# Order of work at the group borders and in the set-up of a mixer kernel: the first decay matmul ahead of transposes and scores, and the decay chain in one piece on VectorE

### What is the reference?

```python
hbc = silu(conv1d_4_taps(proj_xBC) + conv_b)            # x, B, C
dt = softplus(dt_proj + dt_bias);  Abar = dt * -exp(A_log)
A_cs = cumsum(Abar, -1)
scores = C @ B^T                                         # per group
Y = (scores * exp(segsum(Abar))) @ (x * dt) + D * x      # whole sequence at once gives the same sum
g = Y * silu(gate);  g *= rsqrt(mean(g*g) + EPS);  out = (g * norm_weight) @ W_out
...
x = layernorm(x + out);  x = layernorm(x + experts(x))
```

### What does the change do?

Two parts. At the borders of groups 1 to 7, `open_group` now issues the last gate unit and the first differences before the two transposes and the scores; at group 0 the differences come between the transposes and the scores. A wait of the first differences for the middle taps of that group goes with it, as they share banks with units 10 and 11. In the set-up, VectorE runs the taps of units 0 to 3, then the decay chain in one piece, then the taps of units 4 to 11, with the copy of dt and two small operations (which stood ahead of the first taps) before unit 11; ScalarE's order of group 0's units, gates and silus, and with it TensorE's, is changed to fit.

```diff
-SQ_STEPS, MAX_STEPS, DT_STEPS, SIM_STEPS, CS_STEPS = 3, 4, 5, 8, 24
+SQ_STEPS, MAX_STEPS, DT_STEPS, CS_STEPS, SIM_STEPS = 3, 4, 5, 21, 24
+TAPS_AHEAD = 4
...
-FIRST_ACT = [("u", 0), ("u", 1), ("u", 2), ("u", 3), ("g", 0), ("g", 1), ("u", 4), ("s", 0), ("u", 5), ("g", 2),
-             ("u", 6), ("s", 1), ("g", 3), ("u", 7), ("g", 4), ("u", 8), ("s", 2), ("u", 9), ("g", 5), ("u", 10),
-             ("s", 3), ("g", 6), ("u", 11), ("g", 7), ("s", 4), ("s", 5)]
+FIRST_ACT = [("u", 0), ("u", 1), ("u", 2), ("u", 3), ("g", 0), ("g", 1), ("u", 4), ("g", 2), ("u", 5), ("g", 3),
+             ("u", 6), ("s", 0), ("u", 7), ("s", 1), ("g", 4), ("g", 5), ("g", 6), ("g", 7), ("u", 8), ("u", 9), ("s", 2),
+             ("u", 10), ("s", 3), ("u", 11), ("s", 4), ("s", 5)]
...
                 b, p = q // PAIRS, q % PAIRS
+                if q == 0:
+                    pe.wait_ge(mid_taps, CONV_U * (g + 1))
...
             def open_group(g, k):
 
-                turn(g, k, 0, 0)
-                turn(g, k, 0, 1)
-                if not (isinstance(g, int) and g == 0):
+                if isinstance(g, int) and g == 0:
+                    turn(g, k, 0, 0)
+                    turn(g, k, 0, 1)
+                    differences(g, 0)
+                else:
                     unit(g, UNITS - 1)
+                    differences(g, 0)
+                    turn(g, k, 0, 0)
+                    turn(g, k, 0, 1)
                 scores(g, k, 0)
-                differences(g, 0)
...
-            chain(dve.tensor_scalar(sig[:, :], sig[:, :], 1.0, None, ALU.add))
-            chain(dve.reciprocal(sig[:, :], sig[:, :]))
-            dve.wait_ge(dt_ps, 2)
-            chain(dve.tensor_copy(small[:, 20, :], yps[1][0:BATCH, 0:EXPERTS]))
-            assert steps[0] == SIM_STEPS
...
-            for u in range(CONV_U):
+            for u in range(TAPS_AHEAD):
                 taps(0, 0, u)
-                for i in (2 * u, 2 * u + 1):
-                    if i < PIECES:
-                        cs_piece(i)
-                if 2 * u == PIECES + 1:
-                    assert steps[0] == CS_STEPS, steps[0]
+            for i in range(PIECES):
+                cs_piece(i)
+            assert steps[0] == CS_STEPS, steps[0]
+            for u in range(TAPS_AHEAD, CONV_U):
+                taps(0, 0, u)
+                if u == CONV_U - 2:
                     dve.wait_ge(dt_ps, 3)
                     counted(dve.tensor_copy(dt_tok[:, :, :].rearrange("p (s t) h -> p t s h", s=2),
                                             yps[0][:, :].rearrange("p (t s h) -> p t s h", t=NTT // 2, s=2)))
+                    counted(dve.tensor_scalar(sig[:, :], sig[:, :], 1.0, None, ALU.add))
+                    counted(dve.tensor_copy(small[:, 20, :], yps[1][0:BATCH, 0:EXPERTS]))
+            assert steps[0] == SIM_STEPS, steps[0]
+            dve.wait_ge(v_step, steps[0])
+            chain(dve.reciprocal(sig[:, :], sig[:, :]))
             dve.wait_ge(v_step, steps[0])
             dve.wait_ge(consts, CONSTS)
             open_group(0)
```

### What does the profiler show before the change?

One profiled execution on the slowest core, in us unless ns is written; L12 is line 12 of the kernel. 1 busy time (PEld: TensorE's weight loads), 2 busy tenths in 40 slices (PEclk: granted clock), 3 DMA queues, 4 the chain that ended last, 5 costly groups with the idle time before them and its releaser, 6 DMA issues.

```text
span 680.0 us, 10811 instructions
## 1 busy us (share of the span) xinstructions
PE 612.9 (90%) x3500; PEld 432.3 (64%) x3500; DVE 464.9 (68%) x761; ACT 396.5 (58%) x532; POOL 408.6 (60%) x273
## 2 busy tenths in 40 slices
PE   3888899998998899998998989998999899898966
PEld 1665567855785567855686557854786567665735
DVE  6896985299715976299725985299727985388535
ACT  4877546675476636676466646676467545634312
POOL 7268987378661976468761987368673976113401
PEclk9998999999998989999999999999999999999959
DMA  7220300020000300011000300021001004700001
GB/s 265 101 63 4 111 3 3 1 91 24 3 1 6 111 3 3 0 54 63 3 1 6 111 3 3 0 68 48 3 1 34 2 3 100 150 5 1 1 1 62
DMA packets 12696, 25.81 MB, mean 38 GB/s; under 512 B 6164, under 2 KB 9620, under 8 KB 11360
## 3 DMA queue, kind: packets, MB, share of 16 engines
q1 hardware_dynamic: 12352, 23.77, 11.5%
q10 hardware_dynamic: 288, 1.31, 0.5%
HBM read 22.21 MB, written 2.03 MB: 36 GB/s over the span
## 4 chain that ended last, share of the span: by engine, by line
PE 55%; DVE 28%; issue 9%; ACT 3%; POOL 2%; DMA 1%; DVEq 1%; SPq 0%; ACTq 0%; POOLq 0%
PE proj L461 17%; PE misc L552 15%; DVE mix_all L1053 8%; DVE conv L1024 7%; DVE y_all L1062 4%; PE lmat L461 4%; PE yps L523 4%; DVE xdt L1039 3%; PE yps L518 3%; PE misc L477 2%; PE proj L584 2%; PE lmat L502 2%; DVE score L1044 1%; DMA conv<-xT 1%; PE misc L533 1%
## 5 line engine op out<-in xcount | busy, mean ns | idle before, releaser
L1416 POOL TENSOR_TENSOR conv<-conv,shifted 128x506 f32<-128x506 f32 x96 | 159.9, 1669 | 119.8 <-DVE conv L1024 119.6
L1053 DVE TENSOR_TENSOR mix_all<-mix_all,score 128x768 f32<-128x768 f32 x112 | 135.0, 1205 | 54.1 <-ACT mix_all L881 53.4
L461 PE MATMUL proj<-x_hi,w_hi 128*128 128x512 f32 x264 | 117.0, 443 | 19.9 <-DVE conv L1024 17.8
L881 ACT ACTIVATE mix_all<-lmat 128x768 f32<-128x768 f32 x112 | 90.4, 807 | 65.4 <-PE lmat L504 64.9
L552 PE MATMUL misc<-wo_nw,y_all 128*128 128x256 f32 x448 | 106.1, 388 | 9.4 <-DVE score L1044 9.4
L1024 DVE SCALAR_TENSOR_TENSOR conv<-proj,taps,conv 128x510 f32<-128x510 f32 (+1 forms) x152 | 112.6, 741 | 2.7
L461 PE MATMUL proj<-x_hi,w_lo 128*128 128x512 f32 x264 | 104.5, 396 | 0.0
L837 ACT ACTIVATE conv<-proj,taps 128x512 f32<-128x512 f32 x76 | 59.2, 779 | 77.5 <-PE proj L461 77.3
L461 PE MATMUL proj<-x_lo,w_hi 128*128 128x512 f32 x264 | 103.9, 393 | 0.0
L552 PEld LDWEIGHTS misc<-wo_nw,y_all 128*128 128x128 f32 x448 | 84.5, 192 | 26.7 <-DVE score L1044 12.6
L1424 POOL TENSOR_TENSOR y_all<-y_all,gate 128x1024 f32<-128x1024 f32 x31 | 73.4, 2366 | 38.6 <-DVE y_all L1062 38.6
(11 more groups left out here) (207 smaller groups left out, 974.0 us busy)
## 6 DMA issues: line engine op xcount, KB each, us to landing
w_raw<-w_in SPq DMA_DIRECT2D x7, 1280.0 KB, 5.5
wo_raw<-w_out SPq DMA_DIRECT2D x8, 512.0 KB, 5.8
conv<-w_v SPq DMA_DIRECT2D x4, 512.0 KB, 8.3
w_raw<-w_o SPq DMA_DIRECT2D x4, 512.0 KB, 16.1
w_raw<-w_in ACTq DMA_DIRECT2D x2, 640.0 KB, 7.4
conv<-xT SPq DMA_DIRECT2D x2, 512.0 KB, 7.7
acc<-x_rows SPq DMA_DIRECT2D x1, 1024.0 KB, 7.3
cs_l<-cs_l_dram SPq DMA_DIRECT2D x64, 9.0 KB
```

The source lines that it names most:

```text
L461: mm = pe.matmul(unit_bank(n, u), lhsT=w[:, j, k, :], rhs=x[:, k, half * HALF:(half + 1) * HALF], start=(i == 0), stop=(i == len(parts) - 1))
L881: act.activation(mix_all[:, q % MIXES, :], pair, ACT.Exp, scale=-1.0).then_inc(exp_done, 1)
L1053: dve.tensor_tensor(mix[q % MIXES][:, :, :, :], mix[q % MIXES][:, :, :, :], score[b % 2][:, :].rearrange("p (c l) -> p c l", c=3).unsqueez ...
L1416: pool.tensor_tensor(dst, dst, src, ALU.add).then_inc(conv_done, 1)
```

### How fast was the old version?

| | |
|---|---|
| time, median of 3 runs | 686.92 us (682.62 to 687.13) |
| the profiled execution | 681.71 us, span 680.0 us |
| busy: TensorE / VectorE / ScalarE / GpSimd | 90% / 68% / 58% / 60% |
| mean granted TensorE clock | 0.98 |
| chain that ended last | TensorE 55%, VectorE 28%, issue 9%, ScalarE 3% |

### Faster or slower?

Slower: a run takes 0.87% more time than it did.

The change makes the kernel 0.87% slower: 690.51 us (median of 14 runs, 687.66 to 693.45) against 684.44 us (14 runs, 682.62 to 687.81), ratio 1.0087 with a 95% interval of 1.0067 to 1.0107. The prediction was 686 us within 1%, against the 686.92 us measured before at that time: a change of about -1 us. The change measured is +6.1 us.

The account below looks back on a forecast made before the run. The prediction took VectorE as the limit in the set-up and TensorE's idle time as the cost at borders. Its terms, -1 us (set-up) and +1.2 us (borders), gave near 687, a little less at best; forecast 686 us, within 1%.

Parts of the forecast that it names:

- a loss of about 0.2 us at each of seven borders: Borders of groups 1 to 7: TensorE idles about 0.6 us where it idled 0.43, 1.2 us lost in all.
- The bank wait: At each border the scores wait for VectorE to empty the first transpose's bank; TensorE idles about 0.6 us.
- the earlier first exponential buys nothing: At borders: first exponential some 1.3 us earlier, no further gain, as the second product still waits for the second exponential.
- a gain of about 1 us: Set-up: taps start nearly 2 us earlier, the last end about 1 us earlier; the whole kernel gains about 1 us.
- its wait of 1.65 us: Set-up: VectorE's 1.65 us wait for a small matmul before its first taps goes, its copy now behind unit 10.
- the whole kernel moves ahead: From the set-up on: group 1's weight split and first unit hang on ScalarE's chain, so everything comes about 1 us earlier.
- The rival of 692 us: Unbroken decay chain starves TensorE for 8 us, its clock falls, borders lose 0.6 us each without regaining 0.43; no chance given.

### Why was the prediction wrong?

**The main cause of the loss is a wait put right ahead of a loop jump on TensorE, with a lower granted clock behind it.** The change moves the last gate unit ahead of the two transposes. That unit had filled the time in which VectorE empties the first transpose's bank for the scores; now the scores wait 0.46 us for it. With the new order only where groups 2, 4 and 6 open the kernel took 690.47 us against 683.79 (ratio 1.0099), all of the loss; with it only where groups 1, 3, 5 and 7 open it took 683.20 against 683.97 (ratio 0.9981). The loop holds two groups, so groups 2 and 4 open right at its jump back. Eight traces (of the two kernels and six variants) show two jumps each. Behind the jump TensorE was idle for 1.7 to 2.5 us (mean 2.1) in the eight cases with the wait hidden, and for 2.6 to 3.3 us (mean 2.9) in the eight with it exposed, plus the wait of 0.46 us itself. How much of the loss is the jumps' own and how much group 6's comes from these traces and not from timed runs.

That the wait is the cause, and not the early differences, is shown from three sides. With only groups 1, 3, 5 and 7 in the new order the first exponential comes as early as in the change, and nothing is lost (683.20 us). With the differences early but the transposes still ahead of the gate unit the kernel took 684.68 us (ratio 1.0001); the first exponential was at most 0.42 us earlier there, so this is the weaker test. With the gate unit first but the differences last it took 690.38 us (ratio 1.0104); here part of the loss is that the first exponential comes 0.7 us late.

**Step that failed: "a loss of about 0.2 us at each of seven borders".** The bank wait was foreseen, and nearly in its size (0.6 us forecast, 0.46 in the trace). But it was summed as if all seven borders were like that of groups 0 and 1. The trace of before showed a different one: at the borders of groups 2 and 4 TensorE idles about 2 us on "issue" and ScalarE 2.16. An exposed wait ahead of such a jump is not worth its own length: from the last exponential of the group before to its own last one, a group that opens there takes 1.1 us more (78.5 against a mean of 77.4) even where the clock stays up, while the plain borders lose 0.4 us.

Why the idle time behind the jump grows by 0.8 us on top of the wait is argued and not shown. This is how I read it: with the wait hidden, TensorE still has matmuls to do while its sequencer is already at the jump; when the wait stands right ahead of the jump, fewer are left to cover it. It is not a matter of which operation comes last before the jump: with the wait hidden and the scores last the idle times were 2.01 and 1.74 us, with it exposed and the differences last 2.94 and 2.75. The Trainium skill, Advanced Engine Details and Errata, section Sequencer Loop, has the same picture: instructions are pushed into a queue where they wait for semaphores, while control instructions are carried out by the sequencer. The Trainium skill, Runtime: NRT & Kernel Launch, section Instruction fetch mechanics, says that a taken branch out of the fetched pages forces a fetch before work goes on; the trace agrees in that between 60 and 650 us TensorE has idle times of over 1.5 us only at jumps, but doesn't show a fetch.

**Step left out: the clock.** The prediction named a fall of the clock only for the set-up, in a rival. The runs show more falls later on. At the jumps the granted clock fell to 1.2 GHz just behind the idle time in six of eight cases with the longer one, against three of eight with the shorter one. One such fall cost 1.3 to 2.2 us (groups of 78.6 and 79.1 us against 77.4, and of 80.3 to 80.7 against 78.5), and four of the nine were followed by a second fall late in the same group, at a wait of about 1.34 us that every group but the last has; none of the seven jumps without a fall was. But the clock falls at that later wait in other groups too, 10 times in the eight traces in all, so the jumps are one of two places and not the only one.

Eight cases a side are few, but the timed runs point the same way: the mean granted clock is 0.9738 with the borders alone changed and 0.9784 before, 0.9743 with groups 2, 4 and 6 alone and 0.9795 before. Among the 14 runs of the changed kernel 0.974 goes with 687.7 and 688.2 us and 0.964 with 693.0 and 693.5, so about 0.5 us for 0.001. The lower clock is then worth an estimated 2.3 us of the 6.6 us that the borders alone lose. At nearly equal clocks a loss of more than 3 us is left: 687.44 us at 0.978 with the borders alone, 684.01 and 684.32 at 0.977 and 0.979 before. The Trainium skill, TensorE: Matmul & The Clock Gate, section Part 1: The HAM clock gate, lists half rate as the state of an idle array; the traces agree for the idle times at jumps, with matmuls of 0.63 us in place of 0.39 behind one of 3.06 us.

**The sum, put right.** From groups in which the clock stayed up: +0.4 us at groups 1, 3 and 5, +0.7 at group 6, +1.1 at each of the two jumps, -0.9 at group 7, together 3.2 us; with an estimated 2.3 us for the clock 5.5 of the 6.6 us. Some 1.1 us stays unassigned.

**Step mis-sized: the plain borders.** Forecast +0.2 us, measured +0.4. The second differences came 0.13 us later, counted from the last exponential of the group before, about as forecast. The rest is on ScalarE: its first tap for the next group's unit 0, which stands ahead of the second exponential in both kernels, now waits 1.70 us for TensorE's projection of that unit, and the exponential starts 0.87 us behind its differences, 0.54 before. The claim that the earlier first exponential buys nothing held at groups 1 to 6, where a projection unit stands between the first and the second differences. It didn't hold in group 7, where none does: there the second differences wait for the exponential alone, and the group was 0.9 us shorter.

**The set-up.** The forecast was a gain of about 1 us. With the set-up alone changed the kernel took 683.42 us against 683.97, ratio 0.9988 with 1 inside the interval. VectorE did lose its wait of 1.65 us, but gained one of 3.17 us for unit 8, as four gates stand ahead of it on ScalarE. Its last taps ended at 49.92 us with the change and 50.26 with the set-up alone; with the old set-up at 50.54 and 50.59 in two traces and at 50.12 to 50.15 in four. The step from there to "the whole kernel moves ahead" left out that the clock moves too. Group 0's last exponential started at 106.5 and 106.8 us in the two traces with the new set-up, both with the clock at 1.2 GHz for 10.2 us. With the old one it started at 108.2 us in a trace with as long a fall, and at 105.8 and 105.9 in two with a fall of 3.4 us at about 53 us. So the clock is not free in that stretch, it is worth some 2.4 us with the old set-up; between traces with the long fall the new set-up is 1.4 and 1.7 us ahead. Two traces on one side are few.

**The rival of 692 us** came near in number for a reason of its own: it charged the loss to a TensorE starved in the set-up and to 0.6 us at each border. The clock did fall in the set-up (granted clock 0.51 from 50 to 60 us, 0.83 before), but the set-up alone loses nothing, and the borders with their clock lose it all. The forecast of 686 us lies within 1% of 690.51 us only because that range is wider than the whole loss.

### What carries over to other kernels?

Before an instruction that fills a wait is moved, look what stands behind the wait: in front of a loop jump an exposed wait of 0.46 us cost 1.1 us, and more through the clock. Sum by kinds of borders, not by the first one in the trace: a loop body that holds two groups has borders with and without a jump, and they had different answers here. To bring an operation forward, let it change places with the one behind the covered wait (transposes, gate unit, differences, scores: 684.68 us), not with the one that covers it. That order cost nothing, but it brought little: 0.25 us at group 5, the one border of its kind in which the clock stayed up, and nothing at groups 6 and 7, where ScalarE's table load waited for the last gate unit and not for the differences. And compare traces of one kernel with each other before a difference between two kernels is read from single traces: the set-up of before had its first unit at 56.8 us in four traces and at 57.2 in two.

### What did the runs show of the hardware that was not expected?

A jump back in the loop left TensorE idle for 1.7 to 2.5 us even where no wait stood ahead of it, and ScalarE for 2.05 to 2.34. The granted clock sometimes fell right behind that (three of eight cases), and mostly did when the idle time was 2.6 us and more with a wait of 0.46 us ahead of it (six of eight). It also fell, 10 times in eight traces, late in a group, where TensorE had been idle for only 1.34 us. The same kernel then differs from run to run along with the clock: 687.66 us at a mean of 0.974, 693.45 us at 0.964.
